# The softmax sums of 24 images are repeated over partitions by transfers through memory in place of TensorE products

**Profiler page.** One profiled execution on the slowest core, in us unless ns is written; L12 is line 12 of the kernel. 1 busy time (PEld: TensorE's weight loads), 2 busy tenths in 40 slices (PEclk: granted clock), 3 DMA queues, 4 the chain that ended last, 5 costly groups with the idle time before them and its releaser, 6 DMA issues.

```text
span 1100.6 us, 43918 instructions
## 1 busy us (share of the span) xinstructions
PE 1040.6 (95%) x20052; PEld 547.4 (50%) x20052; DVE 595.7 (54%) x632; ACT 458.9 (42%) x895; POOL 162.8 (15%) x312
## 2 busy tenths in 40 slices
PE   5899999899999999999999998999999999999985
PEld 3555555545555554655555445434343343466653
DVE  4687888655556666555556565201223223367754
ACT  2356655233344444134444442233444444465525
POOL 2022222011111111011111110112103012121100
PEclk8999999999999999999999999999999999999999
DMA  9299889488889888489888897578757363100000
GB/s 323 50 218 212 205 187 247 125 244 257 250 260 267 245 244 236 134 257 268 259 263 249 249 232 178 137 174 196 176 135 183 89 158 88 33 7 1 2 2 20
DMA packets 66984, 194.16 MB, mean 176 GB/s; under 512 B 22288, under 2 KB 24848, under 8 KB 59536
## 3 DMA queue, kind: packets, MB, share of 16 engines
q1 hardware_dynamic: 54512, 138.38, 47.0%
q0 software_dynamic: 12288, 52.97, 17.7%
HBM read 138.32 MB, written 52.95 MB: 174 GB/s over the span
## 4 chain that ended last, share of the span: by engine, by line
PE 86%; DVE 7%; issue 4%; ACT 2%; DMA 0%; DVEq 0%; ACTq 0%
PE psum L685 16%; PE psum L671 15%; PE psum L717 12%; PE psum L699 7%; PE psum L644 6%; PE psum L656 5%; PE psum L590 5%; PE psum L578 4%; PE psum L630 2%; PE psum L733 2%; PE psum L741 1%; DVE wspec L1428 1%; PE psum L931 1%; DVE xt L1331 1%; PE psum L781 1%
## 5 line engine op out<-in xcount | busy, mean ns | idle before, releaser
L1143 ACT ACTIVATE x_now<-psum,conv_bias 128x512 f32<-128x512 f32 x256 | 156.9, 688 | 367.6 <-PE psum L699 283.1
L1360 DVE STREAM_TRANSPOSE vt<-psum 128x1024 f32<-128x1024 f32 x64 | 125.3, 1957 | 182.0 <-PE psum L644 182.0
L1331 DVE STREAM_TRANSPOSE xt<-x_now 128x1024 f32<-128x1024 f32 x100 | 199.2, 2029 | 14.6 <-ACT x_now L1143 8.3
L1337 DVE STREAM_TRANSPOSE ft<-psum 128x1024 f32<-128x1024 f32 x50 | 99.8, 1996 | 178.3 <-PE psum L578 178.3
L685 PE MATMUL psum<-halo,conv 64*32 64x512 f32 x3072 | 188.9, 593 | 4.1 <-issue 3.8
L671 PE MATMUL psum<-halo,conv 128*128 128x512 f32 x384 | 182.0, 609 | 0.7 <-ACT x_now L1143 0.7
L515 POOL DMA_DIRECT2D activations<-x_now x192 | 94.4, 492 | 587.6 <-PE psum L685 391.2
L355 ACT ACTIVATE spec<-psum 32x128 f32<-32x128 f32 x372 | 143.7, 386 | 70.7 <-PE psum L590 66.9
L717 PEld LDWEIGHTS psum<-dft,vt 64*64 64x64 f32 x8192 | 130.6, 135 | 73.9 <-issue 72.6
L717 PE MATMUL psum<-dft,vt 64*64 64x64 f32 x8192 | 145.5, 221 | 2.5 <-issue 2.5
L671 PEld LDWEIGHTS psum<-halo,conv 128*128 128x128 f32 x384 | 67.3, 188 | 87.3 <-issue 79.7
(11 more groups left out here) (172 smaller groups left out, 799.2 us busy)
## 6 DMA issues: line engine op xcount, KB each, us to landing
halo<-activations SPq DMA_DIRECT2D x768, 132.0 KB, 3.5
activations<-x_now POOLq DMA_DIRECT2D x192, 264.0 KB, 4.1
wspec<-in_spec SPq DMA_DIRECT2D x64, 256.0 KB, 5.0
xcol<-in_xcol SPq DMA_DIRECT2D x16, 384.0 KB, 5.3
x_now<-in_ser SPq DMA_DIRECT2D x2, 1024.0 KB, 6.6
spec<-in_onehot SPq DMA_DIRECT2D x8, 256.0 KB, 5.7
wspec<-in_causal SPq DMA_DIRECT2D x8, 256.0 KB, 5.9
tower_out<-ft POOLq DMA_DIRECT2D x64, 8.0 KB, 3.6
```

What stands on the lines that cost most here:

```text
L1143: copy(x_now[:, k, 16 * u:16 * u + 16, 0:G], acc[u].rearrange("p (i j) -> p i j", j=G), ACT.Prelu, bias=conv_bias[:, l:l + 1], alpha=SLOPE ...
L1331: vec.transpose(xt[:, 32 * m:32 * m + 32, :], src).then_inc(s_xt, 1)
L1360: vec.transpose(vt[:, k].rearrange("p h r o -> p (h r) o").rearrange("p y o -> p o y"), backed.rearrange("p a b -> p (a b)").rearrange("p ...
```

**Starting point.**

- Time, median of 3 runs (lowest, highest): 1098.75 us (1096.44, 1103.43)
- The profiled execution's own time: 1102.35 us
- Its span: 1100.6 us
- TensorE (PE) busy, share of the span: 1040.6 us, 95%
- VectorE (DVE) busy: 595.7 us, 54%
- ScalarE (ACT) busy: 458.9 us, 42%
- GpSimd (POOL) busy: 162.8 us, 15%
- Chain that ended last, TensorE's share: 86%

**Computes.**

```python
scores = jnp.einsum('bnesd,bntd->bnest', q, k) * d ** 0.5 + causal
att = jax.nn.softmax(scores, axis=-1)
qkv = jnp.einsum('bnest,bntd->bnesd', att, v)
qkv = jnp.where(pad[:, :, None], 0.0, qkv)
```

**Change tried.** The table's products are dropped for images 0 to 23 and kept for images 24 to 31. In their place SyncE writes each group's inverted sums to memory, waits until they are there, and reads them back with eight transfers, each to 16 partitions. The multiplications of these images read the result from SBUF and come four steps later; those of images 16 to 23 stand in steps 31 to 34. The first product of each group of eight images waits for the earlier inversion in place of the multiplications.

```diff
@@ setup
+    sums_d = nc.dram_tensor("inverse_sums", [B // 8 - 1, 128, 128], F32, kind="Internal").ap()
+        divisors = spare_h[:, 0:2048].rearrange("p (k b n) -> p k b n", k=2, b=8)
@@ def divisor(m)
-            return psum[:, 6 + m // 4 % 2, 256:512] if m < 12 else psum[:, m - 12, 0:256]
+            return psum[:, m - 12, 0:256]
@@ SyncE, after the tables of the tail
+            for g in range(B // 8 - 1):
+                sp.wait_ge(s_rec, g + 1)
+                sp.dma_start(sums_d[g], rec[:, g % 2, :]).then_inc(s_kept, 16)
+                sp.wait_ge(s_kept, 16 * (g + 1))
+                if g == 2:
+                    sp.wait_ge(s_oc, 4)
+                for sh in range(2):
+                    for n in range(NH):
+                        at, step = (n, 4) if sh == 0 else (64 + 32 * (n // 2) + n % 2, 2)
+                        to = 64 * sh + D * n
+                        rows = sums_d[g, at:at + 7 * step + 1:step]
+                        sp.dma_start(divisors[to:to + D, g % 2],
+                                     rows.unsqueeze(0).to_broadcast([D, 8, 128])).then_inc(s_wide, 16)
@@ TensorE, def attend(j)
                 if g >= 2 and r == 0:
-                    pe.wait_ge(s_oc, 4 * (g - 1))
+                    pe.wait_ge(s_rec, g - 1)
@@ TensorE, def spread_divisors(m)
                 pe.wait_ge(s_rec, m // 4 + 1)
-                if m == 0:
+                if m == 12:
                     pe.wait_ge(s_table2, 32)
-                if 1 <= m <= 12:
-                    pe.wait_ge(s_oc, m)
-                elif m > 12:
-                    pe.wait_ge(s_df, B)
-                    pe.wait_ge(s_pc, B)
+                pe.wait_ge(s_df, B)
+                pe.wait_ge(s_pc, B)
@@ TensorE, the loop over images
-                if i >= 11 and i % 2 == 1:
-                    spread_divisors((i - 11) // 2)
@@ VectorE, def invert(g)
                 if g >= 2:
-                    dve.wait_ge(s_dv, 4 * (g - 1))
+                    dve.wait_ge(s_kept, 16 * (g - 1))
@@ VectorE, def divide(m)
                 dve.wait_ge(s_num, m // 2 + 1)
-                dve.wait_ge(s_dv, m + 1)
                 q2 = qv[:, 2 * m:2 * m + 2].rearrange("p b e s -> p (b e s)")
-                vec.tensor_tensor(q2, q2, divisor(m), ALU.mult).then_inc(s_oc, 1)
-                if m >= 12:
-                    dve.wait_ge(s_oc, m + 1)
+                if m < 12:
+                    dve.wait_ge(s_wide, 128 * (m // 4 + 1))
+                    each = divisors[:, m // 4 % 2, 2 * (m % 4):2 * (m % 4) + 2].rearrange("p b n -> p (b n)")
+                    vec.tensor_tensor(q2, q2, each, ALU.mult).then_inc(s_oc, 1)
+                else:
+                    dve.wait_ge(s_dv, m - 11)
+                    vec.tensor_tensor(q2, q2, divisor(m), ALU.mult).then_inc(s_ol, 1)
+                    dve.wait_ge(s_ol, m - 11)
@@ VectorE, the loop over images
-                if i >= 12 and i % 2 == 0:
-                    divide((i - 12) // 2)
+                if 16 <= i < 32 and i % 2 == 0:
+                    divide((i - 16) // 2)
+                elif i > 30:
+                    divide(i - 23)
```

More of the change, by code:

```diff
@@ L283, in build @@
         s_dv = sem("t_dv")
+        s_kept = sem("t_sums_kept")
+        s_wide = sem("t_sums_spread")
+        s_ol = sem("t_oc_last")
         s_res = sem("t_res")
```

**Estimate beforehand.** TensorE was taken as the limit in most loop steps, VectorE in two stretches. From 1098.75 us, 5.2 us for products and 1 us for waits came off and 0.5 us for memory was added: 1093 us, range 1089 to 1098 us.

**Effect.** The edit hardly moved the run time (-0.3%).

The changed kernel takes 1095.56 us in the median of 22 runs (1090.24 to 1101.85), the kernel before 1098.7 us beside it (1094.86 to 1104.44). The ratio is 0.997, with a 95% interval of 0.9956 to 0.9985. By this ratio the change saves 3.3 us (the two medians differ by 3.1 us), and between 1.6 and 4.8 us are compatible with the runs. The forecast was 1093 us, with a range of 1089 to 1098 us.

The account below looks back on a forecast made before the run.

Parts of the forecast that it names:

- Twelve calls at 0.65 us, 7.8 us of TensorE's time: Loop over images: each of twelve dropped spreading products costs TensorE 0.65 us (steps of 2.30 against 1.65 us), 7.8 us together.
- Four of them hidden behind VectorE, eight paying in full, 5.2 us: At 1002.5-1009.2 and 1026.2-1040.2 us busy VectorE mostly hides one and three products; the other eight return 0.65 us each.
- About 1 us for waits of TensorE that disappear: Loop: TensorE's waits on VectorE's inversions and multiplications go away, adding about 1 us of gain.
- The way through memory, 8 to 9 us, giving back 0.5 us: Store, wait and eight small-row loads take 8 to 9 us; partly hidden delay in the third group takes off 0.5 us.
- VectorE's wait of 1 to 2 us: Third group, inverted in step 27, multiplied from step 31: the multiplication may wait some 1 to 2 us, about that much hidden.
- The rival of 16 us: Slow 512-byte-row loads make the round trip some 16 us; VectorE stalls 4 to 6 us in two groups; about 1103 us.
- Sum: Whole kernel: 1098.75 - 5.2 - 1 + 0.5 = 1093 us.

**Why the prediction was right, and where its sum was too large.**

The direction and the range held: 1095.6 us lies within 1089 to 1098 us, and the change is a small gain. The main cause is the TensorE time of the twelve calls: with equal products put back, and transfers and later multiplications kept, the kernel took 1098.17 us, ratio to the kernel before 0.9992 (0.9975 to 1.0009), and between the first and the last inversion 57.08 us against 52.99 us, 4.09 us, at full clock in both. The likeliest time, 1093 us, was too low, because it saw a gain of 5.7 us in the loop.

- **Twelve calls at 0.65 us, 7.8 us of TensorE's time:** too high. The price was the difference of two neighbouring steps of the loop, 2.30 us with a call and 1.65 us without. But the step behind a call is 0.10 us shorter than the steps with no call around them (1.75 us), so at that place a call costs about 0.45 us. Where a part of the next images' preparation follows it is 0.64 us. TensorE's busy time between the inversions fell by 5.6 us for all twelve, and the largest single saving was 0.65 us.
- **Four of them hidden behind VectorE, eight paying in full, 5.2 us:** the mechanism was right, the size was not. Three calls were hidden fully (ahead of images 16, 24 and 26), as forecast for three of the four. The fourth forecast as hidden, after the third inversion, paid: together with the next call it gave back 0.87 us. Of those forecast to pay, the one ahead of image 14 gave 0.31 us (what took its place there was not followed), and the last two 0.57 us together, where a wait of TensorE for ScalarE's copy grew from 0.37 to 0.72 us. The measured term is 4.1 us for all twelve.
- **About 1 us for waits of TensorE that disappear:** this step failed. With TensorE's waits for the inversions put back alone, the same stretches took 53.16 us against 52.99 us: 0.17 us. The wait for the multiplications ahead of a group's first product was worth nothing: the two steps behind it took 3.57 and 1.61 us in the kernel before, and 3.57 and 1.62 us without it and with equal products in place of the calls. TensorE waits for its next result instead: 1.29 us for a multiplication at 1038.53 us before, 0.84 us for a subtraction at 1032.62 us after.
- **The way through memory, 8 to 9 us, giving back 0.5 us:** nearly right in time, 7.6 us from the store's issue to the multiplication of the tightest group. VectorE's wait of 1 to 2 us was about 0.2 us (0.66 us in the run with only the waits put back) and wholly hidden, as the last inversion still waited for TensorE. Without any transfer the three stretches between the inversions were the same 18.69, 22.46 and 11.84 us. The median of the whole time was 3.0 us lower without transfers, which no stretch of the loop shows and which stays open. The rival of 16 us did not occur.
- **Sum:** 4.1 us in place of 5.7 us in the loop, and the timed 3.3 us (1.6 to 4.8) are compatible with it. The surplus of 1 us for waits and the 0.5 us taken off were both absent and partly cancelled, which is luck. The profile pair seems to show 5.6 us between the first and the last inversion; 1.54 us of it is a drop of TensorE's clock that the profiled execution before had and the one after had not.

**What to carry to other kernels.**

The time of work taken from the bound engine is an upper limit, even where the share of busy time says 95%: go through the loop step by step, and for each step look who would be waited for next. Read the price of a piece of work against steps that have no such piece before or behind them either: here the neighbour was itself shortened, and 0.45 us passed for 0.65 us. A wait in the trace for an engine that is itself behind is no gain to be had by removing the wait. And before a difference of two traces is put down to a change, compare the granted clock of the same stretches.

**What the runs showed of the hardware.**

Drops of TensorE's clock to the lower of its two levels, 1.2 GHz, came at the same two places of the loop, but not in every execution. The first lay ahead of the first inversion in five of the seven kernels' profiles (the kernel before, after, both with the residual moved, and that with only the waits back) and was absent in two; it makes the stretch from the first subtraction to the first inversion 30.4 to 30.5 us long in place of 29.05 us. The second was in two of the seven (the kernel before, and the kernel after with the residual moved), and cost 1.54 us in the former. In the kernel before TensorE had waited 1.64 us for ScalarE shortly ahead of it; but it had waited 1.64 us there in the run with products back too, and 2.08 us in the kernel after, where the clock stayed at its higher level. Here is the run with products back in the same two places, without either drop:
```profile
985.00:989.00 4.00, 3.54 (x47) 2.45 (x48) 3.47 (x13) 3.77 (x8) 0.00 (x0) 1.00 0.01 2
1008.00:1012.00 4.00, 4.00 (x36) 2.68 (x35) 2.36 (x7) 2.97 (x7) 0.72 (x1) 1.00 0.00 0
```
As drops come with products and without, they are not shown to be an effect of the change; whether it makes them rarer stays open. They are part of the spread of the times: of the 22 runs of the kernel after, the one with the highest mean clock (0.997) took 1090.24 us and the one with the lowest (0.987) 1100.96 us.

VectorE's multiplications of the last group ran into GpSimd's masks. The first two and the last two of the four multiplications of images 16 to 23 in the kernel after (min/median/max ns, first and last start):
```profile
L1559 DVE TENSOR_TENSOR zt<-zt,halo x2: 420/422/425, 1041.4 to 1041.7; 128x256 f32<-128x256 f32 x2
...
L1559 DVE TENSOR_TENSOR zt<-zt,halo x2: 947/948/948, 1042.1 to 1042.9; 128x256 f32<-128x256 f32 x2
```
Reading both inputs from SBUF while GpSimd works on its masks, one takes 0.95 us in place of 0.42 us. In the kernel before, where one input came from PSUM, all sixteen lay between 0.40 and 0.42 us, and GpSimd's masks at 0.74 us at most, against 0.91 us now. No mask ran during any of those multiplications, so the kernel before does not show that an input from PSUM avoids this. The slower multiplications cost nothing here: the last inversion then waited 0.75 us for TensorE. The Trainium skill, "SBUF — State Buffer", section "SBUF: two separate sides", says that a VectorE operation with two SBUF inputs and a GpSimd operation that reads SBUF exclude each other on a shared pair of ports, and that the one which comes later is blocked. By that rule, the trace agrees: 0.42 against 0.95 us.
